# The image step of the feed-forward stage moved from second place to last

## What was changed

The order of steps becomes batch 0 to 7, then the image. The image step gets homes of its own: `hidden_of` (rounded activations, in unused space of `kf`), `turned_x` (bank 7 for the transposes of its input) and `down_tiles` (bank 0 for its sums). A special round for `now.image` handles batch 7 and the image tile together on each engine, and the round after it does nothing on TensorE and VectorE. GpSimd's adds are ordered anew, and its last adds for batch 6 wait until VectorE has scaled batch 7's input. The image tile is stored last, by 2 transfers in place of 8.

```diff
@@ -249,12 +261,8 @@
         def mlp(b, pair=None, odd=0):
 
             s = Step(b, pair, odd)
-            if s.image:
-                s.n, s.before, s.par = 1, QT, 1
-            elif not (isinstance(b, int) and b == 0):
-                s.n, s.before, s.par = b + 1, b * QT + 1, 1 - odd
-
-            s.before_two = QT if isinstance(s.n, int) and s.n == 3 else s.before - 2 * QT
+            s.par = s.n % 2
+            s.before_two = s.before - 2 * QT
             return s
 
         def tile(a, t):
@@ -322,7 +330,7 @@
         def mlp_schedule(round_of):
 
 
-            order = [mlp(0, 0, 0), mlp(None)] + [mlp(b, b // 2, b % 2) for b in range(1, B)]
+            order = [mlp(b, b // 2, b % 2) for b in range(B)] + [mlp(None)]
             steps = [None, None] + order + [None, None]
             for i in range(1, len(steps) - 1):
                 round_of(steps[i], steps[i - 1], steps[i + 1], steps[i - 2] if i > 1 else None)
@@ -366,15 +374,13 @@
                 sp.dma_start(out[bass.ds(b, 1), IMG:T, :].rearrange("a (q p) c -> p (a q) c", p=P),
                              hid[:, bass.ds(b * QT, QT), :]).then_inc(stored, 16)
 
-            store_text(0, QT)
-            sp.wait_ge(out_ready, QT + 1)
+            for b in range(B):
+                store_text(b, b * QT + QT)
+            sp.wait_ge(out_ready, B * QT + 1)
             for parity in range(2):
-                for g in range(PAIRS):
-                    at = 64 * parity + IMG * g
-                    sp.dma_start(out[2 * g + parity, 0:IMG, :], hid[at:at + IMG, TILES - 1, :]).then_inc(stored, 16)
-            with sp.Fori(1, B) as b:
-                store_text(b, b * QT + QT + 1)
-            sp.wait_ge(stored, 16 * (B + B))
+                sp.dma_start(out.rearrange("(g a) t c -> a g t c", a=2)[parity, :, 0:IMG, :],
+                             hid[64 * parity:64 * parity + 64, TILES - 1, :]).then_inc(stored, 16)
+            sp.wait_ge(stored, 16 * (B + 2))
 
 
         @block.gpsimd
@@ -481,18 +487,25 @@
             def round_of(now, last, then, before):
                 if last:
                     powers3(last)
-                if before:
+                if now and now.image:
+                    pool.wait_ge(xs_ready, last.before + last.nt)
                     finish(before)
-                if last:
+                elif last and last.image:
+                    add_b2(before)
                     add_b2(last)
-                if now:
-                    for g in POOL_SQUARES:
-                        square(now, g)
-                if then:
-                    powers2(then)
-                    add_x2(then)
-                if last and not (now or then):
+                    finish(before)
                     finish(last)
+                else:
+                    if before:
+                        finish(before)
+                    if last:
+                        add_b2(last)
+                    if now:
+                        for g in POOL_SQUARES:
+                            square(now, g)
+                    if then:
+                        powers2(then)
+                        add_x2(then)
 
             pool.wait_ge(constants_ready, 1)
             mlp_schedule(round_of)
@@ -798,7 +811,7 @@
             def turned(s):
                 dve.wait_ge(xq_turned, s.n + 1)
                 at_least(dve, up_done, s.n * G)
-                ps = bank[1][:].bitcast(BF16).rearrange("p (a n) -> p a n", a=2)
+                ps = turned_x(s)
                 V.tensor_copy(xqt[:, :, 0:s.nw], ps[:, :, 0:s.nw]).then_inc(xqt_ready, 1)
 
             def quantize(dst, raw, inv):
@@ -854,25 +867,47 @@
                 for q in range(0, s.nt, 2):
                     n = min(2, s.nt)
                     dve.wait_ge(down_done, s.before + q + n)
-                    V.tensor_tensor(y2[:, q:q + n], tile_pair(q // 2)[:, 0:n], twice(scale2[:])[:, 0:n], ALU.mult).then_inc(y2_ready, n)
+                    V.tensor_tensor(y2[:, q:q + n], down_tiles(s, q // 2)[:, 0:n], twice(scale2[:])[:, 0:n], ALU.mult).then_inc(y2_ready, n)
+
+            def last_rounds(text, image):
+                quantize_x(text)
+                gate(image, 0)
+                turned(text)
+                residual3(image, 0)
+                statistics3(image, 0)
+                scale_hidden(text, 0)
+                quantize_x(image)
+                scale_hidden(text, 1)
+                turned(image)
+                round_hidden(text, 0)
+                round_hidden(text, 1)
+                scale_hidden(text, 2)
+                round_hidden(text, 2)
+                for pair in range(G // 2):
+                    scale_hidden(image, pair)
+                for pair in range(G // 2):
+                    round_hidden(image, pair)
+                scaled_out(text)
+                scaled_out(image)
 
             def round_of(now, last, then, before):
+                if now and now.image:
+                    last_rounds(last, now)
+                    return
+                if last and last.image:
+                    return
                 first = not (now or last)
-                short = now and now.image
                 if then and not first:
                     gate_y(then)
                 if now and not last:
                     prepare_ffn_1()
                 if last:
                     quantize_x(last)
-                if then and short:
-                    residual2(then)
-                if last:
                     turned(last)
                 if now and not last:
                     prepare_ffn_2()
                     prepare_scales()
-                if then and not (first or short):
+                if then and not first:
                     residual2(then)
                 if last:
                     scale_hidden(last, 0)
@@ -1028,7 +1063,7 @@
                     A.activation(kf[:, g, 0:s.nw], bank[4 + g % 2][:, 0:s.nw], ACT.Relu, bias=bias[:, 6 + g:7 + g], scale=1 / WSCALE).then_inc(kf_relu, 1)
 
             def squares(s):
-                for g in ACT_SQUARES:
+                for g in range(G) if s.image else ACT_SQUARES:
                     act.wait_ge(kf_relu, s.n * G + g + 1)
                     A.activation(kf[:, g, 0:s.nw], kf[:, g, 0:s.nw], ACT.Square).then_inc(kf_ready, 1)
 
@@ -1046,18 +1081,20 @@
             def hidden(s, pair):
                 g = 2 * pair
                 act.wait_ge(ge_rounded, s.n * (G // 2) + pair + 1)
-                if pair == 0:
+                if pair == 0 and not s.image:
                     at_least(act, down_done, s.before)
-                A.activation(hq[:, g:g + 2, 0:s.nw], ge[:, g:g + 2, 0:s.nw], ACT.Copy, bias=-MAGIC).then_inc(hq_ready, 1)
+                A.activation(hidden_of(s)[:, g:g + 2, 0:s.nw], ge[:, g:g + 2, 0:s.nw], ACT.Copy, bias=-MAGIC).then_inc(hq_ready, 1)
 
             def round_of(now, last, then, before):
                 if now:
                     relus(now)
                     squares(now)
+                if now and now.image:
+                    gate(now, 0)
                 if last:
                     gelus(last)
                 for q in range(QT):
-                    if now and q < now.nt:
+                    if now and not now.image:
                         gate(now, q)
                     if last and q == 0:
                         hidden(last, 0)
@@ -1255,7 +1292,7 @@
 
                 pe.wait_ge(kf_ready, s.n * G + G)
                 if last:
-                    pe.wait_ge(gelu_ready, last.n * G + 2)
+                    pe.wait_ge(gelu_ready, last.n * G + (0 if s.image else 2))
                 for q in range(s.nt):
                     cols = slice(q * P, (q + 1) * P)
                     at_least(pe, gated, s.before + max(q - 1, 0))
@@ -1271,7 +1308,9 @@
             def turn_x(s):
                 pe.wait_ge(xq_padded, 1)
                 pe.wait_ge(xq_ready, s.n + 1)
-                ps = bank[1][:].bitcast(BF16).rearrange("p (a n) -> p a n", a=2)
+                if s.image:
+                    pe.wait_ge(y2_ready, s.before - QT)
+                ps = turned_x(s)
                 for q in range(s.nt):
                     cols = slice(q * P, (q + 1) * P)
                     pe.transpose(ps[:, 0, cols], xq[:, q, 0:P], idb[:])
@@ -1282,8 +1321,10 @@
                 pe.wait_ge(xqt_ready, s.n + 1)
                 for g in range(G):
 
-                    if g == 0:
-                        at_least(pe, gated, s.before + s.nt)
+                    if s.image:
+                        pe.wait_ge(gelu_ready, s.n * G - G + g + 1)
+                    elif g == 0:
+                        at_least(pe, gated, (now if now and now.image else s).before + (now if now and now.image else s).nt)
                         at_least(pe, gelu_ready, s.n * G)
                     elif g == 2 and now:
                         pe.wait_ge(kf_relu, now.n * G + G)
@@ -1296,22 +1337,30 @@
                 if then:
```

(29 more changed lines are left out.)

## The computation

```python
h = concatenate([image_tokens, txt], axis=1)          # (8, 528, 192)
h = h + attn(layernorm(h))                            # k, v, r, bi-directional wkv scan, then:
    # x = x + sr * y @ Wo.T
    # z = ln(x);  kf = square(relu(z @ Wk_f.T))       # 192 -> 768
    # x = x + sigmoid(z @ Wr_f.T) * (kf @ Wv_f.T)     # 768 -> 192
h = h + ffn(layernorm(h))
    # xq = round(clip(x / a, -8, 7));  x1 = gelu(xq @ wq1.T * s1 + b1)   # 192 -> 768
    # hq = round(clip(x1 / a2, -8, 7)); x2 = hq @ wq2.T * s2 + b2        # 768 -> 192
```

## Baseline

| quantity | value |
|---|---|
| median of 3 runs | 532.47 us (532.45 to 533.03) |
| profiled execution, time / span | 532.79 / 531.0 us |
| TensorE busy | 435.9 us, 82% |
| VectorE busy | 393.2 us, 74% |
| ScalarE busy | 247.4 us, 47% |
| GpSimd busy | 246.4 us, 46% |
| mean granted TensorE clock | 0.909 of full |
| chain that ended last, by engine | PE 75%, DVE 9%, issue 6%, ACT 5% |

### Profiler output for the unedited kernel

The page is one execution under the profiler, slowest core; times in us unless marked ns, Lnnn a source line. Parts: engine busy times, 40 slices in busy tenths (PEclk is TensorE's granted clock), DMA queues, the critical chain, the costliest instruction groups (busy, mean ns, idle before and its releaser), DMA issues.

```text
span 531.0 us, 6850 instructions
## 1 busy us (share of the span) xinstructions
PE 435.9 (82%) x2435; PEld 324.8 (61%) x2435; DVE 393.2 (74%) x813; ACT 247.4 (47%) x369; POOL 246.4 (46%) x258
## 2 busy tenths in 40 slices
PE   5899997577788777777866865989999999999943
PEld 5654544455566655555753653786968778786812
DVE  5778955989989989998755465385979797786553
ACT  0256664533322332333113426556675857676622
POOL 2233511966664554566220243425475746556051
PEclk9999998878888878878986997899999999999975
DMA  8600000000000000000004000100000000000000
GB/s 337 187 0 1 0 2 1 0 0 1 1 0 1 1 0 0 0 1 0 0 5 153 1 1 0 31 2 7 1 31 2 30 1 31 31 0 31 2 30 30
DMA packets 10609, 12.66 MB, mean 24 GB/s; under 512 B 720, under 2 KB 9296, under 8 KB 10576
## 3 DMA queue, kind: packets, MB, share of 16 engines
q1 hardware_dynamic: 9712, 9.77, 5.6%
q10 hardware_dynamic: 864, 2.47, 1.2%
HBM read 8.99 MB, written 3.24 MB: 23 GB/s over the span
## 4 chain that ended last, share of the span: by engine, by line
PE 75%; DVE 9%; issue 6%; ACT 5%; POOL 3%; DMA 1%; ACTq 0%; POOLq 0%; DVEq 0%
PE psum L1126 20%; PE psum L1264 12%; PE psum L1190 12%; PE psum L1181 6%; PE psum L1182 5%; PE psum L1303 3%; PE psum L1268 3%; PE psum L1120 2%; PE psum L1292 2%; PE psum L1293 2%; DVE psum L704 2%; PE psum L1218 2%; DVE k_all L707 2%; ACT z L1002 1%; PE psum L1219 1%
## 5 line engine op out<-in xcount | busy, mean ns | idle before, releaser
L1181 PE MATMUL psum<-k_all,id 128*128 128x272 f32 (+1 forms) x96 | 42.9, 541 | 40.0 <-DVE k_all L707 36.2
L1264 PE MATMUL psum<-vf_w,arena 128*128 128x192 f32 x396 | 70.7, 328 | 2.7 <-ACT arena L1033 2.0
L1190 PE MATMUL psum<-arena,id 128*128 128x272 f32 (+1 forms) x240 | 61.9, 408 | 8.9 <-POOL arena L432 5.6
L1264 PEld LDWEIGHTS psum<-vf_w,arena 128*128 128x128 f32 x396 | 64.0, 190 | 4.5 <-ACT arena L1033 2.4
L1190 PEld LDWEIGHTS psum<-arena,id 128*128 128x128 f32 x240 | 48.3, 202 | 18.8 <-DVE arena L699 9.6
L1181 PEld LDWEIGHTS psum<-k_all,id 128*128 128x128 f32 x96 | 24.9, 271 | 49.4 <-issue 44.0
L420 POOL TENSOR_TENSOR arena<-arena 128x1056 f32<-128x1056 f32 x12 | 23.4, 1947 | 67.7 <-DVE psum L664 67.7
L1028 ACT ACTIVATE arena<-psum,bias 128x512 f32<-128x512 f32 (+1 forms) x54 | 34.9, 652 | 32.6 <-PE psum L1126 32.6
L1044 ACT ACTIVATE arena<-psum,col,scale 128x512 f32<-128x512 f32 (+1 forms) x54 | 35.7, 744 | 21.8 <-PE psum L1293 21.5
L993 ACT ACTIVATE psum<-psum 128x1056 f32<-128x1056 f32 x12 | 12.4, 1035 | 66.2 <-PE psum L1182 66.2
L1182 PE MATMUL psum<-arena,z 128*128 128x272 f32 (+1 forms) x96 | 39.8, 505 | 0.0
(11 more groups left out here) (176 smaller groups left out, 1095.0 us busy)
## 6 DMA issues: line engine op xcount, KB each, us to landing
hid<-txt SPq DMA_DIRECT2D x8, 384.0 KB, 3.8
out<-hid SPq DMA_DIRECT2D x8, 384.0 KB, 2.6
arena<-kf_src ACTq DMA_DIRECT2D x1, 768.0 KB, 6.7
arena<-w SPq DMA_DIRECT2D x1, 768.0 KB, 6.6
arena<-rows SPq DMA_DIRECT2D x1, 672.0 KB, 5.2
arena<-attn_w ACTq DMA_DIRECT2D x1, 576.0 KB, 4.5
vf_w<-vf_src ACTq DMA_DIRECT2D x1, 576.0 KB, 9.2
arena<-tok_w SPq DMA_DIRECT2D x1, 576.0 KB, 11.1
```

The lines of the kernel that those rows point to most:

```text
L1181: pe.matmul(gain[par][:, cols], id32[:], slot(k_all, j)[:, at:at + n], start=True, stop=False)
L1190: mm = pe.matmul(gain[par][:, cols], id32[:], part, start=i == 0, stop=i == 2)
L1264: pe.matmul(ps[:, 0:C], kf[:, g, cols], vf_w[:, g], start=g == 0, stop=g == G - 1)
```

## Expected

TensorE was taken to bound the steady rounds, waiting for VectorE, ScalarE and GpSimd at both ends. Gated products ending at 481.1 us plus a 30.7 us drain gave 511.8; 1.5 to 1.8 more gave 513.4 us, range 510.2 to 517.0.

## On the chip

New time over old: 0.965, so faster.

| kernel | median us | ratio to before, 95% interval |
|---|---|---|
| before, same runs | 532.46 (531.73 to 533.03) | |
| changed | 513.82 (513.32 to 514.08) | 0.965 (0.9633 to 0.9666) |

The change takes 18.6 us off. The span of the profiled execution falls from 531.0 to 511.5 us. First, the page of the changed kernel: its span, TensorE's busy time, the granted clock in 40 slices, and the chain that ended last.

A forecast was written before the change was run, and what follows sets the result against it.

The forecast's parts named there:

- the 27.2 us: Image round in second place, before the change: 308.6 to 335.8 us, laid to batch 0's up-and-down chain with little beside it.
- batch 1's products would start 2.3 us after batch 0's gated ones: Start of the pipeline without the image round: only transposes and their copies lie between, so start at 310.9 us.
- six full rounds of 24.7 us: From batch 1's products to batch 7's: steady rounds, bringing batch 7's products to 459.1 us.
- The gain there: At the start of batch 7's products: 459.1 us in place of 482.1, 23.0 us earlier.
- The image's attention output: In batch 7's round, 20.9 us before: adds about 1.1 us, so gated products end near 481.1 us.
- What the drain took back: After batch 7's gated products: the drain grows from 28.1 us to 30.5 to 31 us.
- Its first step: Start of the drain: image's squared and gated products stand ahead of batch 7's transposes, ending 9 us in; 2 us lost.
- VectorE's work for the image between batch 7's hidden pieces: In the drain, between batch 7's roundings: the image's work on VectorE costs about 1 us more.
- All that comes behind batch 7's hidden work: End of the drain: the image's GELUs, 2.2 us, rounding and last add, partly under batch 7's products down.
- The forecast way to end slower: At the drain: image round, 27.2 us, added whole as its serial chain stays; 537.8 us; given little, slower 0.02.
- Holding GpSimd's adds for batch 6 back: Scaling of batch 7's input in the drain: without the adds beside it, transposes could start about 1 us sooner.
- The span was forecast: Whole profiled execution: batch 7's gated products end at 481.1 us, plus a drain of 30.7, about 511.8 us.

The follow-up runs named there:

- the last experiment: Changed kernel with GpSimd's last adds for batch 6 no longer waiting until VectorE has scaled batch 7's input; 512.26 us, ratio 0.9633.

## Afterwards

### Why the prediction was right

**Main cause.** The kernel before gave the image tile, a quarter of a batch's work, a round of its own in the running pipeline, and that round took 27 us, more than a whole batch's 24.7. Two chains of dependent work run through a round, however small its own step is. One is that of the batch before, here batch 0: statistics, scaling, transposes, products up, GELU, rounding, products down. The other is the preparation of the batch behind, here batch 1: attention output, residual sum, second normalization, transposes. A batch's own products cover both, and TensorE is busy for 24.8 us of 24.8; the image's, less than 5 us of them, do not, so TensorE idled 9.7 us of 27.2, at a mean granted clock of 0.81 of full. With the image step taken out altogether, the kernel took 509.9 us, a ratio of 0.9585: the image cost 22.1 us before and costs 3.5 us now (22.0 and 2.5 us by the traces). The drain at the end of the stage already had such a chain with nothing beside it, and the image's work fits largely into its holes.

**What the forecast left out of the round.** It gave the 27.2 us to batch 0's chain alone. But 7.5 of the 9.7 idle us were two waits that VectorE ended: 2.5 us for the copy of batch 0's transposed input, which VectorE made after batch 1's residual sum and statistics, and 5.0 us for batch 1's normalized input. Batch 0's rounded activations came only 0.1 us ahead of that input, as both stand in VectorE's one order of work, so the waits alone don't part the two chains. With the image between batches 3 and 4, batch 3's products down started 24.6 us after its gated ones; with the image last and no batch behind it, in the same code, batch 7's started after 19.5 us. So about 5 us of the round were the next batch's preparation. This left the forecast of the time untouched, since the round as a whole goes away. Whether another order of VectorE's work would have made the image cheap in second place was not run.

**Where the time left.** The forecast was that batch 1's products would start 2.3 us after batch 0's gated ones and that six full rounds of 24.7 us would bring batch 7's to 459.1 us. They started at 310.99 and 459.27 us. The gain there was 22.8 us (23.0 forecast): 24.8 us from the round, less 2.1 because the round after the short one had been short itself. Run in the middle of the pipeline, between batches 3 and 4, the image step cost the same (532.0 us, ratio 0.9998): so it is the short round that costs, not the second place, the weight preparation or the stage's start.

**A term that was not there.** The image's attention output was put at 1.1 us on batch 7's round, for 22.0 us in all. The round took 20.8 us in both kernels: its 0.81 us of products filled a wait of about the same length for VectorE's copy of the transposed input. Products added to the bottleneck engine cost nothing where that engine already waits.

**What the drain took back.** Forecast 30.5 to 31 us in place of 28.1, measured 31.4. Its first step held: batch 7's transposes were to start 9 us into the drain, as the image's products stand ahead of them for 2 us, and started at 8.8, with their input ready at 6.7; before it was 7.9. VectorE's work for the image between batch 7's hidden pieces was to cost 1 us; from the last GELU to the products down it cost 1.9. The image's input is not all of that: GpSimd adds the last bias to five tiles in the same stretch, and two of VectorE's scalings beside it took 1.14 and 1.07 us, the one behind them 0.80; the image's own scaling took 0.64 us here and 0.37 in the kernel with the order alone changed. I estimate 0.9 us for this (0.33 + 0.26 + 0.27), since VectorE had no gap there; a run with these adds moved was not made. The forecast had no term for the clock, and 1.2 us came back by it before that, as the transposes and the products up ran at the full clock (the first two products up start 0.22 us apart, where it was 0.40 to 0.43) and the GELUs behind them took 4.12 us and not 4.62. All that comes behind batch 7's hidden work was left 0.6 us (30.7 - 28.1 + 1 - 2 - 1) and cost 1.7, most of it because VectorE scales and rounds the image's activations before it touches batch 7's sums, which were done by then. The Trainium skill, TensorE: Matmul & The Clock Gate, "Wait — 56ns, not 53.3ns?", gives starts 426.7 ns apart for 512 columns at 1.2 GHz and 215.7 ns at 2.4 GHz; the trace agrees, with 0.43 and 0.22 us.

**The forecast way to end slower.** It was that the image's round of 27 us would go whole to the end, at 537.8 us. Even with the old code for the image's round and the old shared buffers, only the order changed, the kernel took 516.6 us: the drain grew by 8 us and not by 27, since the image's first products need nothing of batch 7's and run while that batch's input is scaled. The special round brought the drain down by another 4.7 us (3.1 us by the measured times): it scales the image's input and runs its products up before batch 7's products down. Its parts were not taken apart, but for GpSimd's wait below.

**A part that does not pay.** Holding GpSimd's adds for batch 6 back until VectorE has scaled batch 7's input makes that scaling 1.25 us and not 2.32. The forecast counted 1 us for it, and let the image's products use it up. With the wait taken out, batch 7's transposes started 8.8 us into the drain all the same, and the time was no longer (ratio 0.9633, interval 0.9609 to 0.9658, against 0.965): TensorE is busy with the image's gated products at that point. The Trainium skill, GPSIMD Engine Reference, "8. Key points", says that GpSimd shares its SBUF interfaces with VectorE, and that they contend when a VectorE instruction is in a 2-port perf mode or has two SBUF inputs. The trace agrees in that the same four scalings take 2.33 us beside the adds and 1.25 us alone; it does not show which of the two conditions holds.

The total is closer than its terms. The span was forecast at 511.8 us and was 511.5: batch 7's products started 0.2 us later than forecast, its round was 1.2 shorter and the drain 0.7 longer. That these offset each other in part is luck. The profiled execution took 513.3 us, below the 513.4 forecast, and the median is 513.8.

### What to carry to other kernels

In a software pipeline a short step costs as much as a long one when its round must cover the serial chain of the step before it and the preparation of the step behind it; look for the round whose busy share falls, and compare its length with a full step's, not with its own work. See in that round which engine ends the long waits and what it did first. Put the odd short step where a chain already runs bare, at the drain, and let its products start before the long step's, if it has buffers of its own. A priced delay counts only where nothing else holds the engine at that point: the extra attention products cost nothing, and holding back the adds gained nothing.

### What was unexpected of the hardware

- The stage before the edit is not equally long in every trace: batch 0's products started between 284.6 and 287.1 us in six traces whose code up to there is the same, and they took 8.4 us in four of them and 8.7 in the other two. What causes it was not looked for; it is larger than the last experiment's whole question.
- Work added ahead of a chain sped the chain up. With the image's products in front, the granted clock was 1.00 for the 10.3 us after batch 7's gated products, where 9.6 us after them had a mean of 0.85 before the change, and from the first product up to the end of the GELUs it took 0.9 us less. With the image step taken out, all of batch 7's products up started 0.43 us apart, and the GELUs took 4.98 us.
